# Gate projections and Silus of a chunked selective scan placed in other steps

## What was changed

The units of the four gate projections on TensorE (`Z` 0 to 3) stand in steps 5, 6, 7 and 8 in place of 5, 6, 8 and 9, and in step 6 the unit comes ahead of the ranks. On ScalarE the Silus of `Z` stand in steps 7 and 9 in place of 8 and 11, and the four Silus of the taps' result in step 10 in place of 10 and 11. No instruction's size, and no count of them, is changed in the tables.

```diff
 PE_STEPS = {
...
-    5: [("Z", 0)], 6: [("RK", SIDE), ("Z", 1)], 8: [("Z", 2)], 9: [("Z", 3)],
+    5: [("Z", 0)], 6: [("Z", 1), ("RK", SIDE)], 7: [("Z", 2)], 8: [("Z", 3)],
...
 ACT_STEPS = {
...
-    8: [("Z", 0), ("Z", 1)], 10: [("SILU", 0), ("SILU", 1)], 11: [("Z", 2), ("Z", 3), ("SILU", 2), ("SILU", 3)],
+    7: [("Z", 0), ("Z", 1)], 9: [("Z", 2), ("Z", 3)], 10: [("SILU", 0), ("SILU", 1), ("SILU", 2), ("SILU", 3)],
```

## The computation

```python
xz = x @ W_in.T
x_in, z = jnp.split(xz, 2, axis=-1)
xc = silu(depthwise_conv(x_in, W_conv, taps=4) + b_conv)   # the scan's input
dt = softplus(xc @ W_dt.T + b_dt)
Bm, Cm = xc @ W_B.T, xc @ W_C.T
# for each token: h = exp(dt*A)*h + dt*B*x ; y = sum over 16 states of h*C
out = (y * silu(z)) @ W_out.T
...
routing_weights = softmax(router_logits)                    # of the normed rows
top_idx = top_k(routing_weights + e_score_bias, 6)
```

## The kernel as it stood

| what | before |
|---|---|
| time, median of 3 executions (lowest to highest) | 1735.22 us (1734.59 to 1739.16) |
| the profiled execution's own time, and its span | 1734.96 us, 1732.7 us |
| mean granted TensorE clock | 0.844 of full speed |
| VectorE busy | 1470.2 us, 85% of the span |
| TensorE matmul busy | 1260.3 us, 73% |
| ScalarE busy | 880.9 us, 51% |
| GpSimd busy | 1164.7 us, 67% |
| one scan (L1024, VectorE), one `hc` (L1033) | 1268 ns, 1204 ns |
| one decay (L861, ScalarE) | 681 ns |
| VectorE's scans waiting for a decay (L1024 on L861), whole scan stage | 26.8 us in 17 waits, longest 3.1 |
| the same, from 330 to 910 us | 10.2 us in 5 waits, longest 2.3 |
| TensorE's `spread_c` (L748) idle before, most of it for VectorE's `hc` | 298.8 us |

### One profiled run, no edit

The page is one execution under the profiler, slowest core; times in us unless marked ns, Lnnn a source line. Parts: engine busy times, 40 slices in busy tenths (PEclk is TensorE's granted clock), DMA queues, the critical chain, the costliest instruction groups (busy, mean ns, idle before and its releaser), DMA issues. The chain is left out here.

```text
span 1732.7 us, 26107 instructions
## 1 busy us (share of the span) xinstructions
PE 1260.3 (73%) x5848; PEld 892.7 (52%) x5911; DVE 1470.2 (85%) x2748; ACT 880.9 (51%) x1750; POOL 1164.7 (67%) x772
## 2 busy tenths in 40 slices
PE   6556667748567666764856766565699999999996
PEld 2334334535434443543543444454478788887653
DVE  3899999989999999998999999996466666666597
ACT  4766656655655656665555663541233333333224
POOL 0756746759858966985985896784577555555674
PEclk9788789679688778977967876776799999999998
DMA  8112002103202301310230230624766555555676
GB/s 274 46 34 71 19 26 67 43 24 108 94 1 89 125 15 55 118 54 24 105 98 1 75 113 26 250 71 151 245 202 205 176 178 175 171 177 170 248 288 219
DMA packets 103886, 200.60 MB, mean 116 GB/s; under 512 B 16496, under 2 KB 63728, under 8 KB 102768
## 3 DMA queue, kind: packets, MB, share of 16 engines
q1 hardware_dynamic: 78544, 129.22, 24.0%
q0 software_dynamic: 21024, 66.09, 10.1%
q10 hardware_dynamic: 4224, 4.19, 0.7%
HBM read 124.74 MB, written 74.71 MB: 115 GB/s over the span
## 5 line engine op out<-in xcount | busy, mean ns | idle before, releaser
L937 POOL TENSOR_TENSOR dbu<-dtu,bb 128x1024 f32<-128x1024 f32 x256 | 603.6, 2358 | 268.6 <-DVE hc L1033 264.1
L1024 DVE TENSOR_TENSOR_SCAN h<-da_ps,carry,dbu 128x512 f32<-128x512 f32 x512 | 627.8, 1268 | 34.4 <-ACT da_ps L861 26.8
L861 ACT ACTIVATE da_ps<-early_room,a_neg 128x512 f32<-128x512 f32 x512 | 348.5, 681 | 323.0 <-DVE h L1024 321.6
L759 PE MATMUL y_ps<-identity,hc 128*128 128x128 f32 x2048 | 341.4, 323 | 115.1 <-DVE hc L1033 114.1
L759 PEld LDWEIGHTS y_ps<-identity,hc 128*128 128x128 f32 x2048 | 306.6, 170 | 38.5 <-issue 23.4
L736 PE MATMUL px<-early_room 128*128 128x512 f32 x576 | 307.3, 665 | 13.8 <-issue 7.0
L1486 POOL DMA_INDIRECT results<-g,place x224 | 214.8, 959 | 148.3 <-issue 96.1
L1033 DVE TENSOR_TENSOR hc<-h,cb_ps 128x1024 f32<-128x1024 f32 x256 | 308.1, 1204 | 6.4 <-PE cb_ps L748 2.9
L748 PE MATMUL cb_ps<-bc,sel 128*128 128x512 bf16 x194 | 90.0, 464 | 298.8 <-DVE hc L1033 298.7
L748 PEld LDWEIGHTS cb_ps<-bc,sel 128*128 128x128 bf16 x256 | 26.4, 103 | 513.8 <-DVE hc L1033 498.1
L426 POOL DMA_INDIRECT expert_rows<-x,rows_at x192 | 193.6, 1008 | 60.1 <-issue 40.7
(11 more groups left out here) (193 smaller groups left out, 1542.1 us busy)
## 6 DMA issues: line engine op xcount, KB each, us to landing
xg<-expert_rows SPq DMA_DIRECT2D x224, 160.0 KB
bb<-b_rows SPq DMA_DIRECT2D x128, 256.0 KB, 3.3
early_room<-results SPq DMA_DIRECT2D x32, 768.0 KB, 7.3
early_room<-guT_d SPq DMA_DIRECT2D x8, 1024.0 KB, 12.6
expert_rows<-pads POOLq DMA_DIRECT2D x2, 2560.0 KB, 10.6
early_room<-xT_d SPq DMA_DIRECT2D x8, 512.0 KB, 3.9
xr<-x_d SPq DMA_DIRECT2D x8, 512.0 KB, 5.1
x_rows<-x SPq DMA_DIRECT2D x8, 512.0 KB, 4.2
```

The source lines that it names most:

```text
L759: mm = pe.matmul(y_ps[:, t, m * P:(m + 1) * P], hc[:, s % 2, m, t * P:(t + 1) * P], ident[:], is_transpose=True, start=(s % NST == 0 and m ...
L861: act.activation(da_ps[:, m, :], dt[par][:, mt, :], ACT.Exp, scale=a_neg[:, mt, n:n + 1]).then_inc(da_full, 1)
L937: pool.tensor_tensor(dbu[:, s % 2], dtu[:, MH * half:MH * (half + 1), :], bb[:, n, :].unsqueeze(1).to_broadcast([P, MH, CH]), ALU.mult).th ...
L1024: ve.tensor_tensor_scan(h[:, s % HR, m, :], da_ps[:, m, :], dbu[:, s % 2, m, :], carry[:, n, m0 + m:m0 + m + 1], ALU.mult, ALU.add).then_i ...
```

## A guess before measuring

VectorE bounds the scan stage. Each full chunk adds 4.5 + 1.7 + 2.8 - 2.35 = +6.7 us, five chunks 33 us; with some 5 us for each of the first two and 2 for the last, +45 us: 1780 us, range 1765 to 1793.

## On the chip

New time over old: 1.0222, so slower.

The changed kernel took 1775.58 us, the median of 4 runs (1773.14 to 1776.36), against 1737.19 us for the kernel before on the same chip (also the median of 4): a ratio of 1.0222, with a 95% interval of 1.0208 to 1.0235. The change makes the kernel 38 us slower.

A forecast was written before the change was run, and what follows sets the result against it.

The forecast's parts named there:

- new stop of 4.5 us: Scan stage, step 8 of a full chunk: first decay ready at 505.65, VectorE wants to scan at 501.14.
- One small term: TensorE's step 6: Z 1, ahead of the ranks, gains about 0.4 us, ending at 502.9 in place of 503.30.
- new stops of 1.7 and 2.8 us: Full chunk: step 10's decay comes 1.7 us late after Z 3; step 11's scan then waits about 2.8 us.
- old stop of 2.35 us: Ahead of step 12's scan: the one stop per full chunk that the change can give back, 2.35 us.
- The first and last chunks: Scan stage: the first two, without a choice, lose some 5 us each; the last, without taps, some 2 us.
- sum of +45 us: Whole kernel: 33 us from five full chunks plus the first two and last, all on the path to the experts.
- way to the other side: Z 1 and Z 3 early enough: only stops fall away, about 2.35 us in seven chunks, 1719 us; chance of faster 0.04.

## Review

### Why the prediction was right, and what it missed

The prediction was 1780 us in a range of 1765 to 1793, slower with a chance of 0.93. The changed kernel took 1775.58 us, 2.22% more than the one before. The main cause is the order on TensorE: a gate unit (Z 1) is reached only after VectorE's choice of experts, and another (Z 3) only after VectorE's taps of the convolution, because each stands behind `hc`, the product that VectorE makes after that task. ScalarE, one engine later, now waits for both units ahead of the decays that VectorE needs next; before the change their Silus stood later in its list. With Z 1 in TensorE's step 5 and Z 3 in its step 7, and nothing else changed, the kernel took 1720.71 us, 55 us less than the changed one.

- **What bounds the stage.** VectorE runs back to back in the scan stage and pays for each late decay. Its waits for decays rose from 26.8 to 76.4 us, by 49.6, and the span of the profiled execution by 41.2.
- **Z 1.** The prediction put a new stop of 4.5 us ahead of step 8's scan. It measured 4.32 to 5.13 us in the six chunks with a choice of experts. One small term failed: standing ahead of the ranks, Z 1 was to end 0.4 us earlier. In one full chunk it began 2.11 us after the start of its step in place of 2.53, but took 3.37 us in place of 2.97, and so gained nothing. With Z 1 alone moved ahead of the choice, into TensorE's step 5, the kernel took 1751.27 us and that stop was gone in those chunks; ScalarE's two Silus and two table loads of step 7 then fit with 3.60 us to spare.
- **Z 3 and the four Silus of the taps' result.** The prediction put new stops of 1.7 and 2.8 us ahead of the scans of steps 10 and 11 in a full chunk. They measured 1.53 to 1.90 and 2.64 us. With Z 3 alone moved ahead of the `hc` that follows the taps, into TensorE's step 7, the kernel took 1741.60 us and both were gone in the full chunks. There the stop of step 11 is a consequence of Z 3 too: with the four Silus put into step 10 of the kernel before, and nothing else changed, it took 1727.91 us, 0.43% less than before, and no full chunk had a stop in step 11.
- **The gain.** The old stop of 2.35 us ahead of step 12 did fall away, as said, and was paid for almost four times over: in one full chunk the three new stops sum to 9.28 us (4.89 + 1.75 + 2.64).
- **The first and last chunks.** The prediction gave the first two some 5 us each. The three stops around the gate units there (in the first chunk all this stands two steps later) came to 9.99 us (2.29 + 5.06 + 2.64) and 9.56 us (2.08 + 4.84 + 2.64), against 3.83 us (0.80 + 3.03) and 3.59 us (0.50 + 3.09) before: about 6 us more each. The last was put at 2 us more and had 6.08 us of such stops (5.13 + 0.95) in place of 2.35 (1.35 + 1.00).
- **The step that was missed.** The sum of +45 us was the sum of the stops, and took all other work as unchanged. The stops came to 49.6 us, so the sum was too low by itself; that the total came so near is in part luck, for something else gave time back. VectorE's taps became shorter: their 56 operations took 45.1 us before and 37.5 us after, 7.6 us less. The first tap of each chunk no longer meets a product of GpSimd, since VectorE stands still while that product runs. With it the account closes: 49.6 - 7.6 = 42.0 us, against 41.2 us between the spans of the two profiled executions (38.4 us between the medians).

The prediction also named the way to the other side, both units ready in time, at 1719 us. The kernel with both units moved early does this, with 1720.71 us. So the placement of ScalarE's Silus is sound when the units come in time, and the loss comes from TensorE's order.

That order also puts the two units right behind TensorE's own long waits, where its granted clock was 0.54 and 0.55. From the start of its step to the end of the unit TensorE took 5.48 us for Z 1 and 5.29 us for Z 3, and 2.98 us for the same work in a step with a clock of 1.00. As an estimate from these times, about 2.5 us of the 4.89 us stop and all of the 1.75 us stop are time of the lower clock. Between two chunks the stop did move with the unit: 4.89 us where Z 1 took 3.37 us, and 4.32 us where it took 2.80. No run held the clock up with the order left as it is.

### What to carry to other kernels

When work is moved to an earlier step so that it runs beside a long task of another engine, follow its inputs back through every engine's own list: an input that is produced after a wait on that same long task can't be beside it. Where a producer and its consumer sit on two in-order engines, move the producer ahead of the wait, or the consumer's queue is blocked with all the work behind it. A stop also shifts what runs at the same time elsewhere, so a sum of stops can be off until the overlaps are read again: here 7.6 us of VectorE's work fell away with them.

### What the runs showed of the hardware

A VectorE operation was held up by one on GpSimd. The first tap took 1.84 us in the kernel before and 0.72 us after the change, as the timeline of VectorE has it. Before:

```profile
503.51 1.84 DVE L996 SCALAR_TENSOR_TENSOR early_room<-early_room,w_conv 128x512 f32<-128x512 f32 x1
```

The timeline of GpSimd in the kernel before has a product over that start:

```profile
502.43 2.37 POOL L937 TENSOR_TENSOR dbu<-dtu,bb 128x1024 f32<-128x1024 f32 x1
```

The product ended at 504.80, and the tap 0.55 us later. In all seven chunks with taps of that kernel the first tap ended 0.54 to 0.55 us after the product, whether the two had overlapped for 1.04 or for 1.35 us. After the change:

```profile
524.92 0.72 DVE L997 SCALAR_TENSOR_TENSOR early_room<-early_room,w_conv 128x512 f32<-128x512 f32 x1
```

GpSimd's product had then ended at 521.23 (518.87 + 2.36), and the next began at 531.69. The Trainium skill ("SBUF — State Buffer", section "SBUF: two separate sides") says that a VectorE operation with two inputs in SBUF and a GpSimd operation that reads SBUF hold a shared pair of ports exclusively, so that whichever comes second is blocked until the first is done. The trace agrees: the tap, with two inputs in SBUF, ends at a fixed time after the product's end, however long the overlap, and so waits rather than running slower throughout.

A switch of ScalarE's tables cost little more than the load itself. The load takes 1.28 us and the next activation starts at once (520.52 + 1.28 = 521.80, and the decay starts at 521.82); ahead of the load ScalarE is idle for 0.19 us. The Trainium skill ("ScalarE: Activation LUTs", section "What ACT_TABLE_LOAD costs") gives 1283 ns for the load, which agrees, and about 1380 ns more for a drain, which does not appear here. The measurement decides.

After its wait for the choice of experts TensorE was slow at first. In the changed kernel its granted clock was 1.00 from 504.2 to 507.2 us, before the choice of experts, then no matmul ran from 507.2 to 514.2, and from 514.2 to 520.0 it was 0.56, near the lower of its two levels (1.2 of 2.4 GHz). Z 1 took 3.37 us there; Z 2, just after, in a stretch with a granted clock of 1.00, took 1.88 us.
